# One gelu pass on ScalarE instead of two, with the split into a rounded and a low part made on VectorE

## The chip, the core and the metric

The kernel runs on one core of a Trainium2 chip. The core's engines work side by side, each from its own queue of instructions in order, and wait for one another through semaphores: TensorE (PE) multiplies matrices into PSUM, ScalarE (ACT) applies functions, VectorE (DVE) and GpSimd (POOL) do elementwise work, SyncE (SP) issues most DMAs. DVE and ACT reach PSUM and SBUF, and POOL works in SBUF here. The metric is the device time of one execution in microseconds (us), as the median of several.

## What is computed

Four layers, each a group norm, a small two-matrix network with a gelu between, and a residual add. In the reference, cut to what matters:

```python
x = x + L0(_gn(x), w1, b1, w2, b2)      # einsum, + b1, gelu (tanh form), einsum, + b2
x = x + L1(_gn(x), wi, wo)              # einsum, gelu (erf form), einsum
x = x + L2(_gn(x), wi, wo)              # the same
x = x + L3(_gn(x), w1, b1, w2, b2)      # as L0
```

x is 2 x 8 x 512 x 256 in f32; each layer has 8 experts with matrices of 256 x 1024 and 1024 x 256. `_gn` normalises over 4 groups of the second axis.

## The kernel before

The work is cut into 32 groups (4 layers of 8 experts). A group g has two slabs j of 512 tokens and 8 blocks k of 128 hidden units, so 16 tiles of 128 x 512; there are 512 tiles, numbered n in the order of TILES. For precision every f32 operand is split into a rounded fp32r part (hi) and the rest (lo), and a product is three matmuls: hi by hi, hi by lo, lo by hi.

PE's loop runs, at step n, second(n - 3), which multiplies the gelu's result of tile n - 3 by the second matrix, and then hidden(n), which multiplies the normalised input by the first matrix into hid_ps[n % 3]. Each is six matmuls of 512 columns. second(n) waits for h_ready n + 1.

ACT, in gelu(n) (L451), waits for hidden(n) and makes the gelu twice from the same PSUM tile: L460 writes it rounded into h_hi, L461 writes it at full precision back into hid_ps. Between its gelus ACT also rounds weights (round_half, L466): those of this group's second half behind tiles 1 and 2, those of the next group's first half behind tiles 9 and 11.

DVE, in low_hidden(n) (L565), waits for the gelu and subtracts h_hi from the PSUM tile into h_lo. Its other work stands between these: at the start of each group the two slabs of the group before are added to resid (evict, after tiles 0 and 1) and their statistics made (finish_slab, after tiles 2 and 3); in groups 0 to 3 it also takes in x (statistics, transposes, copies with keep_x, L530).

POOL makes, for each group, four low parts of weights (lo_part, L258, 128 x 1024 each) and normalises the next group's two slabs (L265 x_cur, L270 xn_hi, L272 xn_lo, 128 x 1024 each). In twelve groups it makes a reduction over partitions ahead of that (L281, L301).

All of this order is written by hand; no scheduler moves it.

Of the kernel before, what the change touches and what calls it, by code (L numbers as in the profile page):

```python
# [5 lines left out]
F32 = mybir.dt.float32  # L6
F32R = mybir.dt.float32r
ALU = mybir.AluOpType
# [3 lines left out]
P = 128  # L12
# [3 lines left out]
N = 512  # L16
# [9 lines left out]
LAG = 3  # L26
# [7 lines left out]
GELUS = [ACT.Gelu_apprx_tanh, ACT.Gelu, ACT.Gelu, ACT.Gelu_apprx_tanh]  # L34
# [25 lines left out]
def conv_layers(nc, x, w1s, b1s, w2s, b2s, out):  # L60
# [7 lines left out]
    with ctx:  # L68
        def sb(name, shape, dt=F32):
            return ctx.enter_context(nc.sbuf_tensor(name, shape, dt))  # L70

        def pb(name, shape):
            return ctx.enter_context(nc.psum_tensor(name, shape, F32))

        def sem(name):
            return ctx.enter_context(nc.semaphore(name))
# [10 lines left out]
        xn_lo = sb("xn_lo", [P, 2, J, C * N], F32R)  # L87
        h_hi = sb("h_hi", [P, LAG, N], F32R)
        h_lo = sb("h_lo", [P, LAG, N], F32R)
        x_cur = sb("x_cur", [P, C * N])  # L90
        blocks = sb("blocks", [P, J, T, W])
        b1_cols = sb("b1_cols", [P, 2 * E * K])
# [12 lines left out]
        g_var = sb("g_var", [P, 2, 4])  # L105
        g_tot = sb("g_tot", [P, 2, 2])
        minus_half = sb("minus_half", [P, 2, 2])
        act_first = sb("act_first", [P, 1])


        early = resid[:, 11, :]
# [4 lines left out]
        hid_ps = pb("hid_ps", [P, LAG, N])  # L116
# [29 lines left out]
        gelu_done = sem("gelu_done")  # L146
        h_ready = sem("h_ready")
# [301 lines left out]
        @block.scalar  # L449
        def _(act):  # L450
            def gelu(n):  # L451
                g, j, k = TILES[n]
                layer, e = divmod(g, E)
                bias = 0.0
                if layer in BIASED:
                    at = (BIASED[layer] * E + e) * K + k
                    bias = b1_cols[:, at:at + 1]
                o = hid_ps[:, n % LAG, :]
                act.wait_ge(hid_done, n + 1)
                nc.scalar.activation(h_hi[:, n % LAG, :], o, GELUS[layer], bias=bias)  # L460
                nc.scalar.activation(o, o, GELUS[layer], bias=bias).then_inc(gelu_done, 1)  # L461

            def round_half(g, h, half_of, loaded, rounded):
                raw, hi, _ = half_of(h)
                act.wait_ge(loaded[h], 16 * (g + 1))
                nc.scalar.activation(hi, raw, ACT.Copy).then_inc(rounded, 1)  # L466

            for i, b in enumerate(b1s):
                act.dma_start(b1_rows[i * E * K:(i + 1) * E * K, :],
                              b.rearrange("e (k p) -> (e k) p", p=P)).then_inc(bias_loaded, 16)  # L470
            for i, b in enumerate(b2s):
                act.dma_start(b2_rows[i * E:(i + 1) * E, :], b).then_inc(bias_loaded, 16)

            act.wait_ge(exponent_set, 1)
            nc.scalar.activation(act_first[:, :], minus_half[:, 0, 0:1], GELUS[0])
            round_half(0, 0, w1_half, w1_loaded, w1_rounded)
            round_half(0, 0, w2_half, w2_loaded, w2_rounded)
            act.wait_ge(bias_ready, 1)
            for n in range(G * PER):
                g, i = divmod(n, PER)  # L480
                gelu(n)
                if g == 0 and i == 0:
                    round_half(0, 1, w1_half, w1_loaded, w1_rounded)
                if g == 0 and i == 2:
                    round_half(0, 1, w2_half, w2_loaded, w2_rounded)

                if g > 0 and i == 1:
                    round_half(g, 1, w1_half, w1_loaded, w1_rounded)
                if g > 0 and i == 2:
                    act.wait_ge(out_done, C * J * g)  # L490
                    round_half(g, 1, w2_half, w2_loaded, w2_rounded)
                if g < LAST and i == (12 if g == 0 else 9):
                    act.wait_ge(hid_done, PLACE[g, 1, HALF - 1] + 1)
                    round_half(g + 1, 0, w1_half, w1_loaded, w1_rounded)
                if g < LAST and i == (14 if g == 0 else 11):
                    act.wait_ge(w2_used, g + 1)
                    round_half(g + 1, 0, w2_half, w2_loaded, w2_rounded)
# [3 lines left out]
        def _(dve):  # L501
# [61 lines left out]
                nc.vector.tensor_scalar(v, v, -1.0, EPS, ALU.mult, ALU.add).then_inc(x_vars, 1)  # L563

            def low_hidden(n):  # L565
                dve.wait_ge(gelu_done, n + 1)
                nc.vector.tensor_tensor(h_lo[:, n % LAG, :], hid_ps[:, n % LAG, :],  # L567
                                        h_hi[:, n % LAG, :].bitcast(F32), ALU.subtract).then_inc(h_ready, 1)

            def add_out(g, j, c):  # L570
                layer, e = divmod(g, E)
# [65 lines left out]
            for n in range(G * PER):  # L637
                g, i = divmod(n, PER)
                low_hidden(n)
                if g == 0:  # L640
                    if i == 0:
# [77 lines left out]
```

## Time and profile before

| | us |
|---|---|
| median of 3 runs (lowest, highest) | 1422.25 (1421.6, 1422.38) |
| the profiled execution | 1421.76 |
| its span, first to last instruction | 1420.0 |
| PE busy | 1407.8 (99%) |
| ACT busy | 729.4 (51%) |
| POOL busy | 629.3 (44%) |
| DVE busy | 589.2 (41%) |

The busy shares are averages over the span. Matmuls overlap, so a busy PE says that PE had work at all times and not that each matmul took as long as its record. An engine's record begins when its instruction begins, and a wait inside an instruction is part of its record. In the rows of a timeline the columns are the start and the duration in us, the engine and line, the operation, output and inputs, and in brackets the idle time just before and what ended it. The profile calls weights w_hi, w_lo and w_raw for both matrices, and leaves out buffer numbers.

### The profile page before, as it was taken

The numbers are of one execution on the slowest core, as the hardware profiler recorded it, in microseconds if no ns is written. First come the engines' busy times: TensorE is split into PE (matmuls) and PEld (weight loads), VectorE is DVE, ScalarE is ACT, GpSimd is POOL, SyncE is SP. The second block draws the span as 40 slices with busy tenths as digits, with TensorE's granted clock in tenths as the row PEclk, the third lists the DMA queues.
The fourth block names the chain that finished last, engine by engine and source line by source line (L and its number), as shares of the span: only waits on it lengthen the run. The fifth ranks groups of instructions, "written<-read, shape, count | busy, mean of one in ns | idle before, by whom it ended". The sixth has DMA issues, their size and how long they took to land.

```text
span 1420.0 us, 15959 instructions
## 1 busy us (share of the span) xinstructions
PE 1407.8 (99%) x6233; PEld 1166.8 (82%) x6233; DVE 589.2 (41%) x944; ACT 729.4 (51%) x1156; POOL 629.3 (44%) x401
## 2 busy tenths in 40 slices
PE   8999999999999999999999999999999999999998
PEld 7888888888888888888888888888888888888886
DVE  7767444234443344433344433444324444234443
ACT  3555555555554454454544544545545555555553
POOL 5445443344625553254542545515544473354420
PEclk9999999999999999999999999999999999999999
DMA  9551121111110111111111111112110331232211
GB/s 223 107 118 46 44 60 46 44 30 60 60 60 30 45 60 45 60 45 45 60 30 60 60 31 60 45 45 60 36 53 30 89 90 47 73 89 74 76 30 30
DMA packets 119052, 85.01 MB, mean 60 GB/s; under 512 B 69680, under 2 KB 102592, under 8 KB 118976
## 3 DMA queue, kind: packets, MB, share of 16 engines
q1 hardware_dynamic: 118784, 83.90, 21.9%
q8 instruction: 49, 0.80, 0.2%
q14 instruction: 27, 0.22, 0.1%
q10 hardware_dynamic: 192, 0.08, 0.0%
HBM read 75.58 MB, written 8.39 MB: 59 GB/s over the span
## 4 chain that ended last, share of the span: by engine, by line
PE 98%; DVE 0%; DMA 0%; SPq 0%; POOL 0%; issue 0%; DVEq 0%; ACT 0%; POOLq 0%
PE hid_ps L370 16%; PE hid_ps L372 16%; PE hid_ps L371 16%; PE out_ps L385 16%; PE out_ps L387 16%; PE out_ps L386 16%; DMA w_raw<-w 0%; SPq L192 0%; POOL w_lo L258 0%; DVE x_dev L544 0%; DVE blocks L600 0%; DVE xn_lo L632 0%; ACT w_hi L466 0%; DVE xn_hi L630 0%; DVE resid L577 0%
## 5 line engine op out<-in xcount | busy, mean ns | idle before, releaser
L567 DVE TENSOR_TENSOR h_lo<-hid_ps,h_hi 128x512 fp32r<-128x512 f32 x512 | 353.8, 691 | 802.4 <-ACT hid_ps L461 802.0
L258 POOL TENSOR_TENSOR w_lo<-w_raw,w_hi 128x1024 fp32r<-128x1024 f32 x128 | 310.1, 2427 | 537.8 <-ACT w_hi L466 534.2
L370 PE MATMUL hid_ps<-xn_hi,w_hi 128*128 128x512 f32 x1024 | 398.8, 389 | 0.3 <-DVE xn_lo L632 0.3
L385 PE MATMUL out_ps<-h_hi,w_hi 128*128 128x512 f32 x1024 | 398.6, 389 | 0.2 <-DVE h_lo L567 0.2
L372 PE MATMUL hid_ps<-xn_hi,w_lo 128*128 128x512 f32 x1024 | 398.4, 389 | 0.0
L387 PE MATMUL out_ps<-h_hi,w_lo 128*128 128x512 f32 x1024 | 398.4, 389 | 0.0
L371 PE MATMUL hid_ps<-xn_lo,w_hi 128*128 128x512 f32 x1024 | 398.3, 389 | 0.0
L386 PE MATMUL out_ps<-h_lo,w_hi 128*128 128x512 f32 x1024 | 398.3, 389 | 0.0
L460 ACT ACTIVATE h_hi<-hid_ps,b_cols 128x512 fp32r<-128x512 f32 x256 | 176.7, 690 | 319.5 <-PE hid_ps L372 319.5
L460 ACT ACTIVATE h_hi<-hid_ps 128x512 fp32r<-128x512 f32 x256 | 153.2, 599 | 351.8 <-PE hid_ps L372 351.8
L370 PEld LDWEIGHTS hid_ps<-xn_hi,w_hi 128*128 128x128 f32 x1024 | 192.1, 188 | 40.4 <-DVE xn_lo L632 0.7
L385 PEld LDWEIGHTS out_ps<-h_hi,w_hi 128*128 128x128 f32 x1024 | 192.3, 188 | 40.1 <-issue 0.2
L372 PEld LDWEIGHTS hid_ps<-xn_hi,w_lo 128*128 128x128 f32 x1024 | 192.3, 188 | 40.0
L386 PEld LDWEIGHTS out_ps<-h_lo,w_hi 128*128 128x128 f32 x1024 | 192.3, 188 | 39.8
L387 PEld LDWEIGHTS out_ps<-h_hi,w_lo 128*128 128x128 f32 x1024 | 192.1, 188 | 39.9
L371 PEld LDWEIGHTS hid_ps<-xn_lo,w_hi 128*128 128x128 f32 x1024 | 192.2, 188 | 39.8
L461 ACT ACTIVATE hid_ps<-hid_ps,b_cols 128x512 f32<-128x512 f32 x256 | 167.3, 653 | 0.0
L272 POOL TENSOR_TENSOR xn_lo<-x_cur,xn_hi 128x1024 fp32r<-128x1024 f32 x63 | 151.2, 2400 | 9.6 <-issue 0.4
L461 ACT ACTIVATE hid_ps<-hid_ps 128x512 f32<-128x512 f32 x256 | 151.9, 593 | 0.0
L466 ACT ACTIVATE w_hi<-w_raw 128x1024 fp32r<-128x1024 f32 x128 | 140.0, 1093 | 6.5 <-DMA w_raw<-w 6.5
L265 POOL TENSOR_SCALAR x_cur<-resid,neg_mean,rstd 128x1024 f32<-128x1024 f32 x56 | 67.5, 1205 | 11.4 <-issue 10.7
L505 DVE BATCH_NORM_STATS2 bn<-resid 128x6 f32<-128x512 f32 x108 | 69.5, 686 | 5.3 <-issue 0.4
(69 smaller groups left out, 310.5 us busy)
## 6 DMA issues: line engine op xcount, KB each, us to landing
w_raw<-w SPq DMA_DIRECT2D x128, 512.0 KB, 4.0
out<-blocks SPq DMA_DIRECT2D x64, 128.0 KB, 2.5
blocks<-x SPq DMA_DIRECT2D x32, 128.0 KB, 3.6
resid<-x SPq DMA_DIRECT2D x24, 128.0 KB, 4.5
x<-x SPq DMA_DIRECT2D x8, 128.0 KB, 4.6
resid<-b ACTq DMA_DIRECT2D x2, 32.0 KB
resid<-b ACTq DMA_DIRECT2D x2, 8.0 KB
```

Of the source, the lines that this page charges most:

```text
L258: nc.gpsimd.tensor_tensor(lo, raw, hi.bitcast(F32), ALU.subtract).then_inc(ready, 1)
L272: nc.gpsimd.tensor_tensor(xn_lo[:, g % 2, j, :], x_cur[:, :], xn_hi[:, g % 2, j, :].bitcast(F32), ALU.subtract).then_inc(xn_ready, 1)
L370: nc.tensor.matmul(o, w1_hi[:, c, cols], hi, start=(c == 0), stop=False)
L371: nc.tensor.matmul(o, w1_hi[:, c, cols], lo, start=False, stop=False)
L372: mm = nc.tensor.matmul(o, w1_lo[:, c, cols], hi, start=False, stop=(c == C - 1))
L385: nc.tensor.matmul(o, w2_hi[:, k, c, :], hi, start=(k == 0), stop=False)
L386: nc.tensor.matmul(o, w2_hi[:, k, c, :], lo, start=False, stop=False)
L387: mm = nc.tensor.matmul(o, w2_lo[:, k, c, :], hi, start=False, stop=(k == K - 1))
L460: nc.scalar.activation(h_hi[:, n % LAG, :], o, GELUS[layer], bias=bias)
L461: nc.scalar.activation(o, o, GELUS[layer], bias=bias).then_inc(gelu_done, 1)
L466: nc.scalar.activation(hi, raw, ACT.Copy).then_inc(rounded, 1)
L567: nc.vector.tensor_tensor(h_lo[:, n % LAG, :], hid_ps[:, n % LAG, :], h_hi[:, n % LAG, :].bitcast(F32), ALU.subtract).then_inc(h_ready, 1)
```

## The change

ACT makes the gelu once, at full precision, into a new SBUF tile h_full with one place for each of the three hidden tiles in flight. DVE, after the same wait, casts h_full into h_hi, drains, and subtracts h_hi from h_full into h_lo; that subtraction signals h_ready. hid_ps is no longer written by ACT or read by DVE. The one-element tile act_first, used once at the start, now lies in h_full.

```diff
+        h_full = sb("h_full", [P, LAG, N])
-        act_first = sb("act_first", [P, 1])
+        act_first = h_full[:, 0, 0:1]
...
                 act.wait_ge(hid_done, n + 1)
-                nc.scalar.activation(h_hi[:, n % LAG, :], o, GELUS[layer], bias=bias)
-                nc.scalar.activation(o, o, GELUS[layer], bias=bias).then_inc(gelu_done, 1)
+                nc.scalar.activation(h_full[:, n % LAG, :], o, GELUS[layer], bias=bias).then_inc(gelu_done, 1)
...
             def low_hidden(n):
+
+                full = h_full[:, n % LAG, :]
                 dve.wait_ge(gelu_done, n + 1)
-                nc.vector.tensor_tensor(h_lo[:, n % LAG, :], hid_ps[:, n % LAG, :],
-                                        h_hi[:, n % LAG, :].bitcast(F32), ALU.subtract).then_inc(h_ready, 1)
+                nc.vector.tensor_copy(h_hi[:, n % LAG, :], full)
+                dve.drain()
+                nc.vector.tensor_tensor(h_lo[:, n % LAG, :], full, h_hi[:, n % LAG, :].bitcast(F32),
+                                        ALU.subtract).then_inc(h_ready, 1)
```

On DVE, at the start of a group without biases, before the change (L567 is the subtraction of a tile, L579 the additions to resid, L505 and L507 the statistics):

```order
L579 TENSOR_TENSOR resid<-out_ps,resid 128x512 x2
L567 TENSOR_TENSOR h_lo<-hid_ps,h_hi 128x512
L505 BN_STATS bn<-resid 128x6 x2
L507 BN_AGGR r_mv<-bn 128x2
L567 TENSOR_TENSOR h_lo<-hid_ps,h_hi 128x512
```

And at the same place now (the additions have become L583):

```order
L583 TENSOR_TENSOR resid<-out_ps,resid 128x512 x2
L569 CAST h_hi<-h_full 128x512
L571 TENSOR_TENSOR h_lo<-h_full,h_hi 128x512
L505 BN_STATS bn<-resid 128x6 x2
L507 BN_AGGR r_mv<-bn 128x2
L569 CAST h_hi<-h_full 128x512
L571 TENSOR_TENSOR h_lo<-h_full,h_hi 128x512
```

Each tile has a cast ahead of its subtraction, and the subtraction reads h_full in SBUF where it read hid_ps in PSUM; nothing else on DVE has moved. On ACT, around the rounding of weights in such a group, before:

```order
L461 ACTIVATE hid_ps<-hid_ps 128x512
L466 ACTIVATE w_hi<-w_raw 128x2x512
L460 ACTIVATE h_hi<-hid_ps 128x512
L461 ACTIVATE hid_ps<-hid_ps 128x512
L466 ACTIVATE w_hi<-w_raw 128x1024
```

And now:

```order
L461 ACTIVATE h_full<-hid_ps 128x512 x2
L466 ACTIVATE w_hi<-w_raw 128x2x512
L461 ACTIVATE h_full<-hid_ps 128x512
L466 ACTIVATE w_hi<-w_raw 128x1024
```

One pass stands ahead of each rounding where there were two. PE, POOL and SP keep their orders.

## Rows read from the trace of the kernel before

**Rows 1.** The page: busy us and share by engine; the chain that ended last.
```profile
PE 1407.8 (99%) x6233; PEld 1166.8 (82%) x6233; DVE 589.2 (41%) x944; ACT 729.4 (51%) x1156; POOL 629.3 (44%) x401
PE 98%; DVE 0%; DMA 0%; SPq 0%; POOL 0%; issue 0%; DVEq 0%; ACT 0%; POOLq 0%
```

**Rows 2.** Timeline of one group in the middle, tiles 2 to 4: start, us, engine, operation.
```profile
720.32 2.41 POOL L258 TENSOR_TENSOR w_lo<-w_raw,w_hi 128x1024 fp32r<-128x1024 f32 x1 [13.80 <-ACT w_hi L466]
720.90 0.60 ACT L460 ACTIVATE h_hi<-hid_ps 128x512 fp32r<-128x512 f32 x1 [0.66 <-PE hid_ps L372]
721.40 0.59 ACT L461 ACTIVATE hid_ps<-hid_ps 128x512 f32<-128x512 f32 x1
722.81 1.29 DVE L505 BATCH_NORM_STATS2 bn<-resid 128x6 f32<-128x512 f32 x2
723.11 2.44 POOL L258 TENSOR_TENSOR w_lo<-w_raw,w_hi 128x1024 fp32r<-128x1024 f32 x1 [0.39 <-ACT w_hi L466]
724.17 0.21 DVE L507 BATCH_NORM_AGGREGATE r_mv<-bn 128x2 f32<-128x12 f32 x1
725.75 1.20 POOL L265 TENSOR_SCALAR x_cur<-resid,neg_mean,rstd 128x1024 f32<-128x1024 f32 x1 [0.19 <-issue]
726.14 0.39 PE L385 MATMUL out_ps<-h_hi,w_hi 128*128 128x512 f32 x1
727.11 1.06 POOL L270 TENSOR_SCALAR xn_hi<-x_cur 128x1024 fp32r<-128x1024 f32 x1 [0.16 <-issue]
728.31 2.40 POOL L272 TENSOR_TENSOR xn_lo<-x_cur,xn_hi 128x1024 fp32r<-128x1024 f32 x1
728.86 0.39 PE L385 MATMUL out_ps<-h_hi,w_hi 128*128 128x512 f32 x1
...
733.47 2.39 POOL L272 TENSOR_TENSOR xn_lo<-x_cur,xn_hi 128x1024 fp32r<-128x1024 f32 x1
```

**Rows 3.** Groups of instructions by line: count, busy us, mean ns, idle us before.
```profile
L567 DVE TENSOR_TENSOR h_lo<-hid_ps,h_hi 128x512 fp32r<-128x512 f32 x512 | 353.8, 691 | 802.4 <-ACT hid_ps L461 802.0
...
L461 ACT ACTIVATE hid_ps<-hid_ps,b_cols 128x512 f32<-128x512 f32 x256 | 167.3, 653 | 0.0
...
L461 ACT ACTIVATE hid_ps<-hid_ps 128x512 f32<-128x512 f32 x256 | 151.9, 593 | 0.0
```

**Rows 4.** Timeline of DVE near the start, the first slab's split.
```profile
15.08 0.43 DVE L630 CAST xn_hi<-resid 128x512 fp32r<-128x512 f32 x1
15.58 0.69 DVE L632 TENSOR_TENSOR xn_lo<-resid,xn_hi 128x512 fp32r<-128x512 f32 x1
```

**Rows 5.** Timeline of DVE and POOL in group 0; last, line L544 by itself.
```profile
30.46 2.39 POOL L272 TENSOR_TENSOR xn_lo<-x_cur,xn_hi 128x1024 fp32r<-128x1024 f32 x1
31.12 2.28 DVE L530 COPY resid<-x 128x1024 f32<-128x1024 f32 x1
33.05 1.44 POOL L265 TENSOR_SCALAR x_cur<-x,neg_mean,rstd 128x1024 f32<-128x1024 f32 x1 [0.19 <-issue]
33.48 1.56 DVE L530 COPY resid<-x 128x1024 f32<-128x1024 f32 x1
...
21.41 2.39 POOL L258 TENSOR_TENSOR w_lo<-w_raw,w_hi 128x1024 fp32r<-128x1024 f32 x1 [0.90 <-ACT w_hi L466]
22.36 1.52 DVE L544 TENSOR_TENSOR x_dev<-x_mv,neg_mean 128x1 f32<-128x1 f32 x2
...
L544 DVE TENSOR_TENSOR x_dev<-x_mv,neg_mean x6: 147/160/1446, 22.4 to 149.2; 128x1 f32<-128x1 f32 x2, 128x2 f32<-128x2 f32 x2, 128x4 f32<-128x4 f32 x2
```

**Rows 6.** Timeline of POOL around one reduction over partitions.
```profile
776.42 0.44 POOL L281 PARTITION_ALL_REDUCE g_sum<-g_mv  x1 [7.20 <-issue]
784.22 0.19 POOL L284 TENSOR_TENSOR g_tot<-g_sum 128x4 f32<-128x4 f32 x1 [7.36 <-issue]
```

**Rows 7.** PE near the start; stretches: length, busy us by engine, PEclk, DMA share, GB/s.
```profile
24.41 0.38 PE L408 MATMUL small_ps<-x_dev,spread 128*128 128x2 f32 x2 [0.77 <-DVE x_dev L550]
...
18.05:26.00 7.95, 7.02 (x31) 5.54 (x32) 7.35 (x16) 5.53 (x8) 6.09 (x3) 1.00 0.92 238
```

More of the change, by code:

```diff
@@ L474, in _ @@
             act.wait_ge(exponent_set, 1)
-            nc.scalar.activation(act_first[:, :], minus_half[:, 0, 0:1], GELUS[0])
+            nc.scalar.activation(act_first, minus_half[:, 0, 0:1], GELUS[0])
             round_half(0, 0, w1_half, w1_loaded, w1_rounded)
```

## The prediction

> **What bounds the kernel now.** I read first the page's busy times and its chain of work that ended last: PE is busy for 99% of the span and is 98% of the chain [rows 1]. The stage that matters is therefore the tile loop, and in it PE's own pace. The rows of one group in the middle give that pace: the second matmul of two neighbouring tiles starts at 726.14 and at 728.86, so PE takes 2.72 us a tile, and 512 tiles at 2.72 are 1392.6 of the 1420.0 us. Nothing that ACT, DVE or POOL does counts unless PE has to wait for it. So I ask of each moved piece of work: is h_ready(n), which lets the second matmul of tile n start, still there in time?
>
> The program leaves room for this. Between the end of hidden(n) and second(n) stand four halves of a tile, second(n-2), hidden(n+1), second(n-1) and hidden(n+2), some 5.4 us. In the row of tile 2 of the group that starts near 714 us the gelu begins at 720.90 and second(2) at 726.14 [rows 2].
>
> **The change part by part.** *ACT loses its second pass.* 512 activations of L461 go, 167.3 + 151.9 = 319 us of ACT [rows 3]. ACT isn't on the chain, so this is worth nothing by itself. It has one consequence: a rounding of weights that stands behind a gelu on ACT starts one pass, 0.50 us, earlier, and so does POOL's subtraction behind it.
>
> *DVE's one subtraction becomes a cast and a subtraction.* The old one took 691 ns [rows 3]. The start of the kernel shows both new forms, on tiles of the same size: the cast of 128x512 from f32 to fp32r took 0.43 us, 0.07 us passed for the drain, and the subtraction with both inputs in SBUF took 0.69 us [rows 4]. POOL was idle then. Undisturbed, the chain of a tile stays as long as it was: before, 0.50 to the second pass, 0.59 in it, 0.03 and 0.69, sum 1.81 us from the start of the gelu; now 0.60 + 0.03 + 0.43 + 0.07 + 0.69 = 1.82 us. Against 5.24 us of room (720.90 to 726.14) that leaves 3.4 us. DVE gains 512 x 0.5 = 256 us of work on 589, far below the span. If this were all, the time would not change.
>
> *What the new forms wait for.* The old subtraction read one operand in PSUM, and its mean of 691 ns shows that it never waited for POOL. Other forms do wait [rows 5]. A DVE copy from SBUF to SBUF starts at 31.12, while POOL is in an operation that lasts from 30.46 to 32.85, and ends at 33.40. POOL's next operation, noted from 33.05, takes 1.44 instead of 1.20 us and ends at 34.49. The second copy, ready at 33.48, only ends at 35.04. So the two engines take turns, each for a whole instruction, and a POOL operation that stands waiting gets its turn between two DVE instructions that are 0.08 us apart. A subtraction of one element a partition with both inputs in SBUF, 160 ns otherwise, starts at 22.36 under a POOL operation of 21.41 to 23.80 and takes 1.45 us: it waits too. The cast and the new subtraction are of these two kinds, so each of the 1024 needs a turn against POOL, which is busy for 44% of the span.
>
> The Trainium skill says the same as a rule ("SBUF — State Buffer", section "Who interferes with whom"): the pair of SBUF ports that DVE shares with GpSimd is held by one instruction at a time, by a DVE copy in its two-port mode or a DVE instruction with two SBUF inputs, and the other engine fully blocks. The rows above agree, with waits of 1.3 to 1.7 us. Without such a wait the sum would be zero; the walk below prices it from the rows.
>
> *Prices of a turn, from rows 5.* A copy of 1024 columns ended 0.55 us after POOL let go, both times; a cast of 512 I estimate at half, 0.28. The one-element subtraction ended 0.01 after POOL; 512 columns add 0.69 - 0.16 = 0.53, so 0.54. POOL's x_cur ended 1.09 us after the copy before it, so a POOL operation that had to wait needs its own time less 0.12.
>
> *A walk through one group*, with the rows of the group at 714 us moved by these prices [rows 2]. POOL's first w_lo is due at 720.32 - 0.50 = 719.82, waits for tile 1's subtraction (to 720.00) and ends at 722.29. Tile 2: its gelu ends at 721.50, its cast at 722.29 + 0.28 = 722.57, its subtraction would start at 722.64. POOL's second w_lo is there at 723.11 - 0.50 = 722.61, just ahead, and ends at 725.05; the subtraction ends at 725.59, in time for 726.14. Then DVE makes the statistics of a slab, 1.57 us by its rows (722.81 to 724.38), until 727.24. Meanwhile x_cur ends at 726.67 and xn_hi at 727.89. Tile 3: cast to 728.17, xn_lo from there to 730.45, subtraction to 730.99. PE wanted it at 728.86: **2.13 us late.** The second statistics end at 732.64, x_cur of the next slab at 732.07, its xn_hi at 733.29. Tile 4: cast to 733.57, xn_lo to 735.85, subtraction to 736.39, wanted at 730.99 + 2.72 = 733.71: **2.68 us late.** After that POOL rests and DVE catches up. The two single w_lo later in the group hold up one tile each by at most 2.4 us, inside the 3.4.
>
> Sum: 4.81 us a group. Groups 1 to 30 have this pattern; group 0, where DVE and POOL are busier still, I take as one more; group 31 normalises nothing. 31 x 4.81 = 149 us. In 12 groups (6 with a first, 6 with a second reduction over partitions) the normalising comes later and runs in one piece with two w_lo: eight POOL operations of 14.1 us together, in whose gaps DVE gets eight turns, four tiles. With some 0.35 us lost to each of four subtractions and 0.17 in each of seven gaps that is 16.7 us for what PE wants in 10.9, less 3.4 of room, so 2.4 late. By that the sum is 120 us; I keep 149, since those groups also begin with two w_lo beside the evictions, and hold 120 as a lower size.
>
> *POOL* is delayed by DVE's turns by less than 7 us a group (ten operations, at most 0.69 each), and its results are due later: xn_lo of the next group's second slab, made from 733.47 to 735.86 before [rows 2], is read only when the next group begins, 16 tiles of 2.72 us after this one, near 757. No loss there. The earlier end of ACT's work, and the h_full tile, cost nothing.
>
> The profiled execution took 1421.76 us, its span and 1.76 around it; the median of the runs shown is 1422.25. I add to the median: 1422 + 149 = **1571 us**.
>
> **The rivals.** *The close race goes the other way.* Tile 2's subtraction loses its turn by only 0.03 us. If it wins, it ends at 723.33, the second w_lo at 725.65, and the same walk gives tile 3 in time, tile 4 at 732.95 (1.37 late) and tile 5 at 736.94 (1.27 late): 2.64 x 31 = 82, so 1504 us. The race is too close for the rows to decide more than its likelier side; I give it 0.10.
>
> *DVE keeps its turn*, the case on the other side: the subtraction follows the cast before POOL gets in, or, at 512 columns, needs no turn. The price is then one wait a tile. Tile 3 of the walk ends near 726.5, tile 4 near 729.8, tile 5 near 733.1 against 734.3 wanted: all in time, no loss, about 1422 us. It decides from the 0.08 us between two DVE instructions. For it speaks that only one subtraction of that kind was ever seen waiting, and that it was tiny; against it the second copy, which did lose its turn in just such a gap [rows 5]. 0.12.
>
> *The reductions over partitions hold the pair too.* Each shows a record of 0.44 us and 7.36 us of POOL time behind it, as much again ahead of it [rows 6]. No DVE instruction of the two kinds ran beside one, so no row tells. If a cast had to wait for 7.8 us, 7.8 - 3.4 = 4.4 us would be lost, 12 times, 53 us: 1624. With both stretches, 15 - 3.4 = 11.6, it is 139: 1710. The page of the Trainium skill named above lets an instruction of GpSimd keep the pair from start to end, which would speak for the dearer one. The record is short and the rest looks like work ahead of and behind it, so 0.10 for both.
>
> A lower clock from PE's new waits I leave out: PE waited 0.77 us at 24.41 in a stretch of 7.95 us with PE busy for 7.02 only, and its granted clock stayed at 1.00, the level of 2.4 GHz [rows 7].
>
> **How the numbers follow.** Forecast 0.68, around 1571, from 1542 (the lower size) to 1610 (a third tile late in some groups); race 0.10, 1504; turn kept 0.12, 1422; reductions 0.10, 1624 to 1710. The range 1495 to 1635 leaves out the kept turn and the dearer half of the reductions, 0.17. A measurement of this kernel tells about 0.2% from no change, 2.8 us. Of the kept turn I count 0.08 as same, 0.02 as faster and 0.02 as slower; all else is slower: 0.90.
>
> **What would show it.** In the profile after: the waits should name h_lo on DVE as what ended PE's waits at the second matmul, in two tiles of each group, each 1.4 to 2.7 us; the mean of the cast should be well over 0.43 and of the subtraction well over 0.69 us, with maxima near 2.9, while POOL's operations stay near their old times; ACT's busy time should fall by some 319 us to about 410; PE's pace between the waits should stay 2.72 us a tile. I am wrong if the new subtraction keeps 0.69 us beside a busy POOL, if POOL and not DVE is stretched, or if PE waits for xn or w_lo tiles instead.

## The result and the profile after

The changed kernel takes 1569.4 us (median of 4 runs, 1567.7 to 1573.1) where the kernel before takes 1422.3: 1.1036 times the time, with a 95% interval of 1.1023 to 1.1049. It is slower by 147 us. The forecast was 1571, from 1495 to 1635.

The page of the profiled execution, busy times by engine and the chain that ended last, against [rows 1]:

```profile
span 1565.9 us, 16471 instructions
PE 1466.3 (94%) x6233; PEld 1189.9 (76%) x6233; DVE 1138.2 (73%) x1456; ACT 460.4 (29%) x644; POOL 663.9 (42%) x401
PE 66%; DVE 21%; DVEq 7%; issue 2%; ACT 1%; POOLq 1%; POOL 1%; DMA 0%; SPq 0%
```

PE was 98% of the chain and is 66% now; DVE and its queue have come in with 28%. The groups of instructions name the two that replaced L567 of [rows 3], and the matmul that waits for them (count, busy us, mean ns, idle before and what ended it):

```profile
L569 DVE CAST h_hi<-h_full 128x512 fp32r<-128x512 f32 x512 | 344.7, 673 | 359.7 <-ACT h_full L461 359.1
L571 DVE TENSOR_TENSOR h_lo<-h_full,h_hi 128x512 fp32r<-128x512 f32 x512 | 572.6, 1118 | 39.6 <-issue 1.7
...
L386 PE MATMUL out_ps<-h_hi,w_hi 128*128 128x512 f32 x1024 | 410.7, 401 | 80.9 <-DVE h_lo L571 80.5
```

The subtraction that took 691 ns now means 1118, and the cast means 673 where it took 0.43 us undisturbed [rows 4]. Their single lines (min/median/max in ns) show that this is no slower instruction but a wait in some of them: the median is the undisturbed time, and the longest is near that time and one POOL operation of 2.4 us.

```profile
L569 DVE CAST h_hi<-h_full x512: 371/428/2656, 21.6 to 1555.8; 128x512 fp32r<-128x512 f32 x171
L571 DVE TENSOR_TENSOR h_lo<-h_full,h_hi x512: 691/693/2962, 23.9 to 1556.3; 128x512 fp32r<-128x512 f32 x171
```

The group of [rows 2] lies near 800 us now. Its timeline on DVE and POOL, from the additions of one group to the tile after which DVE has caught up:

```profile
799.30 1.28 DVE L583 TENSOR_TENSOR resid<-out_ps,resid 128x512 f32<-128x512 f32 x2
...
803.63 1.02 DVE L569 CAST h_hi<-h_full 128x512 fp32r<-128x512 f32 x1 [0.33 <-ACT h_full L461]
804.73 2.96 DVE L571 TENSOR_TENSOR h_lo<-h_full,h_hi 128x512 fp32r<-128x512 f32 x1
...
809.26 0.98 DVE L569 CAST h_hi<-h_full 128x512 fp32r<-128x512 f32 x1
810.32 2.70 DVE L571 TENSOR_TENSOR h_lo<-h_full,h_hi 128x512 fp32r<-128x512 f32 x1
...
814.60 0.98 DVE L569 CAST h_hi<-h_full 128x512 fp32r<-128x512 f32 x1
815.65 2.72 DVE L571 TENSOR_TENSOR h_lo<-h_full,h_hi 128x512 fp32r<-128x512 f32 x1
818.29 0.41 DVE L569 CAST h_hi<-h_full 128x512 fp32r<-128x512 f32 x1
...
804.70 2.44 POOL L259 TENSOR_TENSOR w_lo<-w_raw,w_hi 128x1024 fp32r<-128x1024 f32 x1 [0.33 <-ACT w_hi L466]
807.33 1.43 POOL L266 TENSOR_SCALAR x_cur<-resid,neg_mean,rstd 128x1024 f32<-128x1024 f32 x1 [0.19 <-issue]
808.91 1.05 POOL L271 TENSOR_SCALAR xn_hi<-x_cur 128x1024 fp32r<-128x1024 f32 x1 [0.16 <-issue]
810.11 2.36 POOL L273 TENSOR_TENSOR xn_lo<-x_cur,xn_hi 128x1024 fp32r<-128x1024 f32 x1
```

Tiles 2, 3 and 4 each show the pair of waits: a cast of 1.0 us and a subtraction of 2.7 to 3.0, each ending a little behind a POOL operation. At tile 3 the cast ends 0.28 us behind xn_hi (810.24 against 809.96) and the subtraction 0.55 us behind xn_lo (813.02 against 812.47). Tile 2 lost its close race: its subtraction begins at 804.73, POOL's w_lo at 804.70. What PE does at tiles 3 and 4:

```profile
810.73 0.39 PE L373 MATMUL hid_ps<-xn_hi,w_lo 128*128 128x512 f32 x1
813.07 0.50 PE L386 MATMUL out_ps<-h_hi,w_hi 128*128 128x512 f32 x1 [1.95 <-DVE h_lo L571]
...
814.56 0.63 PE L387 MATMUL out_ps<-h_lo,w_hi 128*128 128x512 f32 x1
814.98 0.63 PE L388 MATMUL out_ps<-h_hi,w_lo 128*128 128x512 f32 x1
...
818.42 0.50 PE L386 MATMUL out_ps<-h_hi,w_hi 128*128 128x512 f32 x1 [0.74 <-DVE h_lo L571]
```

The matmul of 813.07 should have followed the one of 810.73 at its pace of 0.23 us, at 810.96: 2.11 us late. The next tile's should have come 2.72 later, at 815.79, and came at 818.42: 2.63 late. But only 0.74 us of that is a wait. Between the two, matmuls are 0.42 us apart instead of 0.23. The windows say why (length, busy us by engine, and third from the end the granted clock):

```profile
811.00:813.07 2.07, 0.12 (x1) 0.00 (x0) 2.02 (x1) 0.60 (x1) 1.88 (x2) 1.00 0.00 0
813.07:814.50 1.43, 1.43 (x4) 1.15 (x5) 1.32 (x3) 0.00 (x0) 1.27 (x2) 0.67 0.00 0
814.50:816.00 1.50, 1.50 (x5) 1.15 (x4) 1.43 (x3) 0.00 (x0) 1.35 (x2) 0.50 0.00 0
...
820.00:823.00 3.00, 3.00 (x15) 2.49 (x14) 1.40 (x3) 0.60 (x1) 0.00 (x0) 1.00 0.02 5
```

After the wait of 1.95 us the granted clock fell to 0.50, the level of 1.2 GHz, and came back later. So the profile leaves two candidates for the 147 us: DVE's turns against POOL, and PE's lower clock behind the waits. Over the whole run PE waits 80.5 us for h_lo at L386, and the mean granted clock is 0.970 instead of 0.997.

### The profile page after: what moved, and what is told of

Its sections match the earlier page's. It is cut to its first block, busy times and chain, and to the rows that moved or that the text cites. A ratio compares the mean times of both kernels' runs of the same rounds, so it can differ in the third digit from the quotient of the medians.

```text
span 1565.9 us, 16471 instructions
## 1 busy us (share of the span) xinstructions
PE 1466.3 (94%) x6233; PEld 1189.9 (76%) x6233; DVE 1138.2 (73%) x1456; ACT 460.4 (29%) x644; POOL 663.9 (42%) x401
## 4 chain that ended last, share of the span: by engine, by line
PE 66%; DVE 21%; DVEq 7%; issue 2%; ACT 1%; POOLq 1%; POOL 1%; DMA 0%; SPq 0%
DVE h_lo L571 15%; PE out_ps L386 11%; PE hid_ps L371 11%; PE hid_ps L373 11%; PE hid_ps L372 11%; PE out_ps L388 11%; PE out_ps L387 11%; DVEq L570 5%; DVE h_hi L569 3%; DVE bn L505 2%; DVEq L506 1%; ACT h_full L461 1%; POOL w_lo L259 1%; DVE blocks L604 1%; POOLq L284 0%
## 5 line engine op out<-in xcount | busy, mean ns | idle before, releaser
L569 DVE CAST h_hi<-h_full 128x512 fp32r<-128x512 f32 x512 | 344.7, 673 | 359.7 <-ACT h_full L461 359.1
L571 DVE TENSOR_TENSOR h_lo<-h_full,h_hi 128x512 fp32r<-128x512 f32 x512 | 572.6, 1118 | 39.6 <-issue 1.7
L259 POOL TENSOR_TENSOR w_lo<-w_raw,w_hi 128x1024 fp32r<-128x1024 f32 x128 | 320.1, 2504 | 633.2 <-ACT w_hi L466 629.5
L386 PE MATMUL out_ps<-h_hi,w_hi 128*128 128x512 f32 x1024 | 410.7, 401 | 80.9 <-DVE h_lo L571 80.5
L371 PE MATMUL hid_ps<-xn_hi,w_hi 128*128 128x512 f32 x1024 | 409.3, 400 | 6.1 <-POOL w_lo L259 6.0
L372 PE MATMUL hid_ps<-xn_lo,w_hi 128*128 128x512 f32 x1024 | 407.3, 398 | 0.0
L461 ACT ACTIVATE h_full<-hid_ps,b_cols 128x512 f32<-128x512 f32 x256 | 176.6, 690 | 537.1 <-PE hid_ps L373 537.1
L461 ACT ACTIVATE h_full<-hid_ps 128x512 f32<-128x512 f32 x256 | 153.1, 598 | 548.3 <-PE hid_ps L373 548.3
L386 PEld LDWEIGHTS out_ps<-h_hi,w_hi 128*128 128x128 f32 x1024 | 194.6, 190 | 145.9 <-DVE h_lo L571 104.3
L266 POOL TENSOR_SCALAR x_cur<-resid,neg_mean,rstd 128x1024 f32<-128x1024 f32 x56 | 78.9, 1410 | 11.4 <-issue 10.5
L271 POOL TENSOR_SCALAR xn_hi<-x_cur 128x1024 fp32r<-128x1024 f32 x63 | 70.5, 1119 | 10.3 <-issue 10.3
L505 DVE BATCH_NORM_STATS2 bn<-resid 128x6 f32<-128x512 f32 x108 | 69.5, 686 | 4.9
```

Source lines behind the costliest of these rows:

```text
L259: nc.gpsimd.tensor_tensor(lo, raw, hi.bitcast(F32), ALU.subtract).then_inc(ready, 1)
L371: nc.tensor.matmul(o, w1_hi[:, c, cols], hi, start=(c == 0), stop=False)
L372: nc.tensor.matmul(o, w1_hi[:, c, cols], lo, start=False, stop=False)
L386: nc.tensor.matmul(o, w2_hi[:, k, c, :], hi, start=(k == 0), stop=False)
L461: nc.scalar.activation(h_full[:, n % LAG, :], o, GELUS[layer], bias=bias).then_inc(gelu_done, 1)
L569: nc.vector.tensor_copy(h_hi[:, n % LAG, :], full)
```

## The experiments

The theory: each cast and each subtraction with two SBUF operands waits for a turn against POOL, two turns a tile are more than the room of a tile holds where POOL's operations stand close together, and PE waits for h_lo. The rivals: DVE simply has too much work; the loss goes with the number of turns, or with POOL's busy time; the lower clock makes the loss.

**Split from PSUM: no turns at all.** The gelu goes back into hid_ps, and DVE reads it there.

```diff
-                nc.scalar.activation(h_full[:, n % LAG, :], o, GELUS[layer], bias=bias).then_inc(gelu_done, 1)
+                nc.scalar.activation(o, o, GELUS[layer], bias=bias).then_inc(gelu_done, 1)
...
-                full = h_full[:, n % LAG, :]
+                full = hid_ps[:, n % LAG, :]
```

> The changed kernel with one difference: ACT writes its one gelu pass back into hid_ps, and DVE casts and subtracts from PSUM, so that no DVE instruction of a tile reads two SBUF operands or copies from SBUF to SBUF. Turns theory (each cast and each subtraction waits for a turn against POOL): no turn is left, the chain of a tile is 0.60 + 0.69 + 0.07 + 0.69, some 2.1 us against 5.2 of room, and PE never waits: 1422 us, within 4. Rival, DVE has too much work (a second pass over each tile, and its statistics beside it): the cast from PSUM is no cheaper than the one from SBUF, so the loss stays, 1569 or more.

Measured: 1427.4 us, 1.0035 times the kernel before (1.0021 to 1.0049). The groups of instructions:

```profile
L569 DVE CAST h_hi<-hid_ps 128x512 fp32r<-128x512 f32 x512 | 349.7, 683 | 427.8 <-ACT hid_ps L461 425.6
L571 DVE TENSOR_TENSOR h_lo<-hid_ps,h_hi 128x512 fp32r<-128x512 f32 x512 | 354.3, 692 | 39.4 <-issue 1.7
```

The cast from PSUM is dearer than one from SBUF (683 ns against 0.43 us), so DVE does more undisturbed work than in the changed kernel, and yet 142 of the 147 us are gone. Too much work on DVE is not the cause. The page "SBUF — State Buffer" of the Trainium skill, section "Who interferes with whom", says that a DVE instruction with at most one SBUF input outside the two-port mode does not contend with GpSimd; the two means of 683 and 692 ns beside a busy POOL agree. The expectation missed by 1 us: 1427 lies just outside its 4.

**One turn a tile, in two ways.** First the subtraction alone from SBUF, with both passes on ACT:

```diff
+                nc.scalar.activation(h_hi[:, n % LAG, :], o, GELUS[layer], bias=bias)
                 nc.scalar.activation(h_full[:, n % LAG, :], o, GELUS[layer], bias=bias).then_inc(gelu_done, 1)
...
-                nc.vector.tensor_copy(h_hi[:, n % LAG, :], full)
-                dve.drain()
```

> Half of the change: ACT makes both passes, the rounded one into h_hi and the full one into h_full, and DVE only subtracts, with both inputs in SBUF. Turns theory: one turn a tile, of at most 2.4 us behind a POOL operation; tile 3 of the walk ends 0.54 after xn_hi near 728.4 and tile 4 near 731.0, against 728.86 and 731.58 wanted: 1422 us, at most 1435 with group 0. If turns cost in proportion to their number: 1422 + 147/2, about 1495. Rival, DVE has too much work: 1422, as there is no second pass.

Measured: 1430.3 us, 1.0057 (1.0042 to 1.0072). Then the cast alone:

```diff
-                nc.scalar.activation(h_full[:, n % LAG, :], o, GELUS[layer], bias=bias).then_inc(gelu_done, 1)
+                nc.scalar.activation(h_full[:, n % LAG, :], o, GELUS[layer], bias=bias)
+                nc.scalar.activation(o, o, GELUS[layer], bias=bias).then_inc(gelu_done, 1)
...
-                nc.vector.tensor_tensor(h_lo[:, n % LAG, :], full, h_hi[:, n % LAG, :].bitcast(F32),
+                nc.vector.tensor_tensor(h_lo[:, n % LAG, :], hid_ps[:, n % LAG, :], h_hi[:, n % LAG, :].bitcast(F32),
```

> The other half: ACT makes both passes, into h_full and back into hid_ps; DVE casts h_full into h_hi from SBUF, and subtracts from PSUM. DVE's work is that of the changed kernel, only the subtraction needs no turn. Turns theory: one turn a tile, 1422 us, at most 1435. If turns cost in proportion: about 1495. Rival, DVE has too much work: 1569, as the two DVE instructions are as long as in the changed kernel.

Measured: 1429.4 us, 1.0053 (1.0038 to 1.0068). In the first kernel the subtractions still wait, up to one POOL operation, and in the second the casts do; the lines are of the first and of the second kernel:

```profile
L570 DVE TENSOR_TENSOR h_lo<-h_full,h_hi x512: 637/693/2920, 21.4 to 1417.6; 128x512 fp32r<-128x512 f32 x171
```

```profile
L570 DVE CAST h_hi<-h_full 128x512 fp32r<-128x512 f32 x512 | 320.2, 625 | 461.1 <-ACT hid_ps L462 460.8
```

PE waits for them for 0.7 and 2.1 us in all. So either half of the change costs 7 or 8 us, and both together cost 147: a turn is free as long as the room of a tile holds it, and the second turn is what uses the room up. A cost in proportion to their number would have given 1495. By the starts of PE's matmuls, at least 27 of the 32 groups lose nothing in either kernel. With the subtraction alone, 3.7 us are lost by the end of group 0 and 3.5 us in groups 6 and 24, where w_lo comes late; with the cast alone, 6 us by the end of group 0.

**The statistics after tiles 6 and 7.** The same work, at another place:

```diff
-                    if g - 1 > 0 and i == 2:
+                    at = 2 if g in (6, 24) else 6
+                    if g - 1 > 0 and i == at:
                         finish_slab(g - 1, 0)
-                    if i == 3:
+                    if i == at + 1:
                         finish_slab(g - 1, 1)
```

> The changed kernel with the statistics (or, in the last layer, transposes) of the group before made after tiles 6 and 7 instead of 2 and 3, in all groups but 6 and 24, so that they no longer stand between the turns of tiles 2, 3 and 4. Same work on every engine. Turns theory, by the walk of the prediction: tile 3 ends at 728.4, in time, tile 4 at 732.6 (1.0 late), tile 5 at 736.7 (1.3 late), about 2.35 a group instead of 4.8; with 18 ordinary groups and the others less changed: 1505 to 1530 us. Rival, DVE has too much work: the same work, 1569.

Measured: 1520.1 us (1509.2 to 1525.5), 1.0679 (1.0635 to 1.0724). The same work takes 49 us less, so the places of DVE's work matter, and its sum cannot account for these 49 us. The gain is uneven: groups 4, 5, 12 and 26 to 29 lose 0.7 to 1.2 us each where they lost 4.9 to 6.6, and the group at 780 us still loses 4.4 of 4.9. The time is in the expected range, but the walk behind it missed the places. In the group at 780 us tiles 4 and 5 were in time. Tile 3 ended earlier than in the walk, since x_cur got no turn at the change of tiles; POOL, then DVE, behind a subtraction of tile 2 that ends at 788.26:

```profile
787.91 1.69 POOL L266 TENSOR_SCALAR x_cur<-resid,neg_mean,rstd 128x1024 f32<-128x1024 f32 x1 [0.19 <-issue]
```

```profile
788.19 0.41 DVE L569 CAST h_hi<-h_full 128x512 fp32r<-128x512 f32 x1
788.68 1.46 DVE L571 TENSOR_TENSOR h_lo<-h_full,h_hi 128x512 fp32r<-128x512 f32 x1
```

x_cur stood waiting from 787.91, but the cast, which follows the subtraction without a gap, took its undisturbed time, and x_cur ended only 1.00 us behind it. So a POOL operation that waits does not get in between every two DVE instructions. In this run it did between each cast and its own subtraction, 0.08 us apart; where a cast followed a subtraction directly, x_cur lost its turn, as here, and xn_hi and w_lo got theirs in all cases but one.

Tile 6 waited 0.15 us, and tile 8 paid most, behind a single w_lo that the moved statistics had pushed it into. DVE, POOL and PE there, and a window behind the wait:

```profile
804.76 2.91 DVE L571 TENSOR_TENSOR h_lo<-h_full,h_hi 128x512 fp32r<-128x512 f32 x1
```

```profile
804.75 2.37 POOL L259 TENSOR_TENSOR w_lo<-w_raw,w_hi 128x1024 fp32r<-128x1024 f32 x1 [5.28 <-ACT w_hi L466]
```

```profile
807.82 0.77 PE L386 MATMUL out_ps<-h_hi,w_hi 128*128 128x512 f32 x1 [1.99 <-DVE h_lo L571]
```

```profile
807.82:810.00 2.18, 2.18 (x5) 1.78 (x6) 1.91 (x4) 0.00 (x0) 0.00 (x0) 0.50 0.58 197
```

**POOL in halves.** Each large POOL operation becomes two of half the columns, as here for w_lo, and in the same way for x_cur, xn_hi and xn_lo:

```diff
-                nc.gpsimd.tensor_tensor(lo, raw, hi.bitcast(F32), ALU.subtract).then_inc(ready, 1)
+                for p in range(2):
+                    cut = slice(p * lo.shape[1] // 2, (p + 1) * lo.shape[1] // 2)
+                    op = nc.gpsimd.tensor_tensor(lo[:, cut], raw[:, cut], hi[:, cut].bitcast(F32), ALU.subtract)
+                op.then_inc(ready, 1)
```

> The changed kernel with each of POOL's large operations (w_lo, x_cur, xn_hi, xn_lo) made in two instructions of half the columns. Turns theory: POOL's work is the same, some 0.1 us longer per instruction, but DVE gets twice as many turns and waits for at most 1.25 us at each; tile 3 and tile 4 of a group then come at most some 1 us late together: 1440 to 1490. Rival, the loss goes with the time that POOL is busy: 1569 or a little more. Rival, DVE has too much work: 1569.

Measured: 1487.2 us (1480.9 to 1496.0), 1.0461 (1.0413 to 1.0510), inside the theory's range and far from what both rivals gave. PE's waits by who ended them:

```profile
PE hid_ps L381 <- POOL w_lo L261: 28.5, 12, 4.5
PE out_ps L396 <- DVE h_lo L581: 13.0, 12, 2.3
```

Waits for h_lo fall from 80.5 to 13.0 us. What is left has another source: with more turns for DVE, POOL is now the one that comes late, with w_lo at the end of a group, 12 times and up to 4.5 us (2 times in the changed kernel). These are the twelve groups with a reduction over partitions; the others of groups 4 to 30 lose at most 1.3 us each, where they lost 4.0 to 6.6.

**What a wait costs by itself.** For the second candidate, the clock, the kernel before got a delay on DVE that has nothing to do with POOL, here with 6 instructions, and in a second kernel with 8:

```diff
             def low_hidden(n):
                 dve.wait_ge(gelu_done, n + 1)
+                if 4 <= n // PER < LAST and n % PER == 13:
+                    for _ in range(6):
+                        dve.drain()
+                        nc.vector.bn_stats(bn[:, 0, :], resid[:, 0, 0:N])
```

> The kernel before the change, with one added delay: in groups 4 to 30, at tile 13, while POOL rests, DVE makes 6 statistics instructions (each 0.69 and 0.07 for a drain) between the gelu's end and the subtraction, whose result nobody reads. That makes h_lo 6 x 0.76 = 4.6 us later, against 3.4 of room: PE should stand still for about 1.1 us in each of 27 groups. If only the standing still counts: 27 x 1.1 = 30, so 1452. If PE's clock also falls after such a wait, as it did in the changed kernel after 1.95 us (the eight matmuls behind it took 0.43 instead of 0.23 us each, 1.6 us): up to 43 more, 1495.

> As the kernel with 6 added instructions, with 8: 6.1 us later against 3.4 of room, so PE stands still for about 2.6 us in each of 27 groups. If only the standing still counts: 27 x 2.6 = 70, so 1492. If the clock falls behind each wait and costs 1.6 us: 1535.

Measured: 1459.4 us (1.0263, 1.0248 to 1.0279) with 6, and 1542.6 us (1.0852, 1.0836 to 1.0868) with 8. PE's waits for h_lo, of the first and of the second:

```profile
PE out_ps L385 <- DVE h_lo L571: 29.1, 27, 1.5
```

```profile
PE out_ps L385 <- DVE h_lo L571: 70.5, 27, 3.0
```

With 6, the loss of 38 us is the 29 us of waits and some 0.3 us for each of the 27. With 8, 121 us are lost on 70.5 us of waits: 50 us more. The 0.3 us for each wait make 8 of these, and 42 are left, 1.6 us for each. A window of each, behind such a wait, names the difference: after 0.96 us of waiting the granted clock stayed at 1.00, after 2.50 us it fell to 0.50.

```profile
728.22:730.00 1.78, 1.78 (x8) 1.47 (x9) 1.14 (x2) 0.17 (x1) 0.00 (x0) 1.00 0.00 0
```

```profile
716.00:718.00 2.00, 2.00 (x6) 1.55 (x5) 0.00 (x0) 0.00 (x0) 0.00 (x0) 0.50 0.08 27
```

The 1.6 us expected for a fall of the clock came out. What both expectations left out is the 0.3 us that a wait costs beside its length, with the clock at 1.00 too: 8 us in all, so 1459 instead of 1452 and 1543 instead of 1535.

**The clock kept up in the changed kernel.** If the fallen clock is dear, does it add to the 147 us, or does it run while DVE is late anyway? PE gets matmuls without use where it stood still:

```diff
+                if g in (8, 11, 12, 15, 16, 19, 20, 23, 26, 27, 29) and n % PER in (3, 4):
+                    for _ in range(7):
+                        nc.tensor.matmul(small_ps[:, :], w2_hi[:, 0, 0, :], xn_hi[:, g % 2, 0, 0:N], start=True, stop=True)
                 pe.wait_ge(h_ready, n + 1)
```

> The changed kernel with PE kept at work where it stood still: in 11 ordinary groups (8, 11, 12, 15, 16, 19, 20, 23, 26, 27, 29) PE makes 7 matmuls of 512 columns, whose result nobody reads, ahead of its wait for h_ready of tiles 3 and 4, 1.6 us each. In the changed kernel it waited there for some 2 us and then ran 8 matmuls at half the clock. If DVE's turns alone set when tile 4 is ready, so that the slower clock is hidden behind them: 1569, within 5. If the slower clock adds to the turns: 11 x 1.6 = 18 us less, 1551.

Measured: 1565.7 us (1563.1 to 1567.9), 1.1011 (1.0996 to 1.1026), against the changed kernel's 1569.4 and 1.1036 (1.1023 to 1.1049): the intervals overlap. In the group of 800 us the clock now stays at 1.00 through the stretch where it had fallen, and tile 4 still waits for h_lo:

```profile
813.00:816.00 3.00, 2.59 (x11) 1.82 (x11) 2.83 (x5) 0.00 (x0) 2.65 (x3) 1.00 0.00 0
...
819.23 0.50 PE L389 MATMUL out_ps<-h_hi,w_hi 128*128 128x512 f32 x1 [0.77 <-DVE h_lo L574]
```

So in the 11 filled groups the lower clock is hidden behind DVE's turns. Measured from PE's first matmul with h_hi of one group to that of the next, each of them loses 4.9 to 5.1 us with the clock kept up and lost 4.9 to 5.0 without; the 18 us of a loss that adds are not there, and the 4 us between the medians do not come from these groups.

In other groups the clock does add. In group 28 of the changed kernel, which was not filled, the wait of tile 3 (2.06 us) left the clock at 1.00, and it fell behind the wait of tile 4, the last of the group. PE's rows, and a window:

```profile
1389.09 0.50 PE L386 MATMUL out_ps<-h_hi,w_hi 128*128 128x512 f32 x1 [2.32 <-DVE h_lo L571]
...
1393.27 0.63 PE L386 MATMUL out_ps<-h_hi,w_hi 128*128 128x512 f32 x1
...
1390.50:1393.50 3.00, 3.00 (x9) 2.32 (x8) 0.69 (x1) 0.00 (x0) 0.00 (x0) 0.50 0.66 229
```

Tile 5 should have come at 1391.81 and came at 1393.27, 1.46 us late, without a wait; the group loses 6.6 us and not 4.9. In groups 2, 5, 7, 10, 14, 22 and 30 the tile behind the last wait is 1.7 us late in the same way. That makes some 14 of the 147 us. It is read from the trace; no run kept the clock up there.

**From PSUM, but from group 4 on.** Where do the 5 us of the split from PSUM come from? Groups 0 to 3 keep the way of the kernel before:

```diff
+                if n < 4 * PER:
+                    nc.scalar.activation(h_hi[:, n % LAG, :], o, GELUS[layer], bias=bias)
                 nc.scalar.activation(o, o, GELUS[layer], bias=bias).then_inc(gelu_done, 1)
...
+                if n >= 4 * PER:
+                    nc.vector.tensor_copy(h_hi[:, n % LAG, :], full)
+                    dve.drain()
```

> The kernel that splits from PSUM, with the way of the kernel before (two passes on ACT, one subtraction) kept in groups 0 to 3. If its 5 us over the kernel before came from the first groups alone, where DVE is full: 1422, within 1, and ACT's lost passes in the other 28 groups are worth nothing. If they came from the loop: 1426 or so.

Measured: 1422.0 us, 1.0002 (0.9993 to 1.0011). The 5 us belong to the first groups, where DVE also takes in x; in the trace of the split from PSUM, 4.8 us of them are lost in group 0. In the other 28 groups ACT's second pass is gone, ACT's busy time falls from 729.4 to 488.4 us, and the time does not move. No version here is faster than the kernel before.

## Why the prediction was right, and where it was not

*What bounds the kernel.* Right: PE's pace between waits stayed at 2.72 us a tile wherever the clock stayed at 1.00, and taking 241 us off ACT without new waits gave nothing (the last experiment).

*The undisturbed chain.* Right: the medians of 428 and 693 ns are the two forms of [rows 4], and with no or one turn the loop keeps its time.

*Turns against POOL.* Right, and shown by taking both, either, or shorter ones. A POOL operation does get in between a cast and its subtraction, at all three tiles of the group shown. That settles the rival by which DVE keeps its turn. One reading was off and nothing hung on it: the waits in [rows 5] are 1.0 to 1.7 us and not 1.3 to 1.7, as the second copy waited from 33.48 to 34.49.

*The walk.* Right to about 0.1 us: 2.13 and 2.68 us late were forecast for tiles 3 and 4, 2.11 and 2.63 were measured. From one group's first addition to the next's, 799.30 to 847.69, it is 48.39 us; 16 tiles of 2.72 are 43.52, so 4.87 are lost, forecast 4.81. The close race went the likelier way. Of the signs, PE's first wait was in the named 1.4 to 2.7 us (1.95) and the second was not: slower matmuls filled it up to 0.74 us. PE waited for h_lo 51 times, where two in each of 31 groups would be 62.

*The sum.* Its total of 149 hides two terms that were mis-sized. The starts of the next groups, the first two with a reduction over partitions, show the first:

```profile
847.69 1.28 DVE L583 TENSOR_TENSOR resid<-out_ps,resid 128x512 f32<-128x512 f32 x2
...
894.26 1.28 DVE L583 TENSOR_TENSOR resid<-out_ps,resid 128x512 f32<-128x512 f32 x2
...
938.69 1.28 DVE L583 TENSOR_TENSOR resid<-out_ps,resid 128x512 f32<-128x512 f32 x2
```

The groups between these lines lose 3.05 and 0.91 us; read in the same way, the twelve groups of this kind lose 0.9 to 4.8 us, 3.5 in the mean. The prediction had worked out 2.4 for them and kept 4.81: 16 us too much. Group 0 was taken as an ordinary one at 4.81 us. Its first addition to resid, at 60.56 in the profile after, stood at 49.53 before: 11.0 us. That addition comes after tile 10, and by PE's first matmul with h_hi of group 1 (80.96, and 67.19 before) it is 13.8. By the start of group 4 the kernel is 27.9 us behind, where four ordinary groups make 19.2: 9 us too little. The other fifteen groups that normalise lose 76 us where 72 were forecast, most of the difference by the clock in groups 5 and 28. The total came out close by luck, because the errors have opposite signs.

*The clock.* Wrong. The prediction left it out, on the strength of one wait of 0.77 us with the clock at 1.00 [rows 7], while its own walk gave waits of 2.1 and 2.7. That row bears on a wait of its length and not on one three times as long: after 1.95 us the clock fell. In the groups tested the turns hid the fall, and in eight others it cost some 14 us, which the total hides with the other errors; behind the 27 added delays, where nothing hid it, it cost 42 us.

*The reductions over partitions* do not hold the pair of ports in the stretches around their short record. DVE's casts ran in the stretch behind one at their undisturbed 0.43 us, and in the 6.4 us ahead of it at 0.37 to 0.42; POOL and then DVE:

```profile
862.58 0.44 POOL L282 PARTITION_ALL_REDUCE g_sum<-g_mv  x1 [6.44 <-issue]
870.59 0.19 POOL L285 TENSOR_TENSOR g_tot<-g_sum 128x4 f32<-128x4 f32 x1 [7.57 <-issue]
```

```profile
865.62 0.43 DVE L569 CAST h_hi<-h_full 128x512 fp32r<-128x512 f32 x1 [1.52 <-ACT h_full L461]
...
868.34 0.43 DVE L569 CAST h_hi<-h_full 128x512 fp32r<-128x512 f32 x1 [1.52 <-ACT h_full L461]
```

So the rival failed: the rule of the Trainium skill that the prediction names there ("SBUF — State Buffer", section "Who interferes with whom"), by which an instruction keeps the pair from start to end, does not reach over these stretches. The record itself does seem to take turns: those of the second reduction rose from 0.43 us in the mean to 0.72, beside subtractions of the usual 0.69.

*ACT's busy time* was to fall to about 410 us and fell to 460.4. The sum subtracted the records of L461, but two records that follow each other overlap by 0.10 us (0.60 long, 0.50 apart in [rows 2]), and the busy time counts the overlap once: 269 us went, 0.53 for each of 512, not 319.

*POOL's results in time.* Nearly right: PE waited for w_lo 2 times, 6.0 us in all, where none was forecast. POOL's busy time rose by 35 us, well within the 7 us a group.

## What to carry to other kernels

Before moving work from ACT or PSUM to a DVE instruction that copies from SBUF to SBUF or reads two SBUF operands, look at how close together POOL's operations stand there: count turns, up to one POOL operation for each such DVE instruction, and compare their sum with the room that the pipeline leaves. In this kernel the number of turns in a chain decided more than DVE's busy share: one turn a tile cost 7 or 8 us, two cost 147, and the same two instructions read from PSUM cost 5. An idle engine's time is worth nothing until something waits for it.

## What was not expected of the hardware

A wait of PE can cost more than its length. After waits of 1.95, 1.99, 2.32 and 2.50 us the granted clock fell from 1.00 to 0.50, for some 3 us behind the wait of 1.95. With 8 added instructions, where nothing hid the fall, it cost 1.6 us a time. After 0.96 us the clock stayed at 1.00. Between these the length alone does not decide: in the changed kernel a wait of 2.06 us (tile 3 of group 28) and one of 2.33 us (at 507.44 us) left it at 1.00, and no run here shows why.
